# A context loop with another order of items on all engines: values singly between pairs of maxima, three of them made a batch and a half ahead

## The chip, the cores and the metric

One Trainium2 chip; the kernel runs on one of its cores. The metric is the device time of one execution in microseconds (us). Several executions of the kernel before were timed, and one was profiled. Engines: PE is TensorE (PEld its weight loads), DVE is VectorE, ACT is ScalarE, POOL is GpSimd, SP is SyncE.

## The reference

A Perceiver of six residual branches on x (16 batches of 64 tokens, 128 features). The branches are a cross attention to a context of 16 x 1601 tokens, an attention, a mixture of experts with its own attention, a linear attention (`_mhla`) twice in a block of its own, a masked attention and a quantized convolution. What matters here are the two that read the context:

```python
x = x + _L0_xattn_ref(_layernorm(x), ctx_1024, ...)     # 16 heads of 8
    k = context @ Wk + bk ; v = context @ Wv + bv
    attn = softmax(q @ k.T / sqrt(8)) ; out = (attn @ v) @ Wp + bp
...
x = x + _L1_xattn_ref(ctx_1024, _layernorm(x), ...)     # mem = ctx_1024, 8 heads of 16
    K = mem @ Wk2 ; A = softmax(K / SCALE).T @ V        # the softmax is over the 16 features of a head
```

Everything that depends on the context alone is computed in one loop over the 16 batches; the rest of the kernel follows it.

## The kernel before

The context of a batch has 1601 tokens: 12 tiles of 128 and one of 65 (`CT` = 13 tiles, `NU` = 7 pairs of tiles). A turn of the context loop handles items of several batches. An item has a letter and an index:

- T (0 to 3): PE transposes four tiles of the raw context into a bank; ACT copies them into `ctxT`.
- K (0 to 3): keys of up to 512 tokens by PE; DVE adds the bias and copies them to `kT`. B (0 to 3): POOL casts them to bf16 (`kTb`).
- V (0 to 6): PE makes values and the second attention's keys for two tiles; ACT copies them with two instructions, into `VK` and `K2`.
- M (0 to 31): PE makes rough bf16 scores of 400 tokens for one group of heads; DVE reduces them to their maximum (L481). Behind M31 DVE reduces once more (L485).
- D: PE turns the maxima, DVE writes them as `NM`. It comes once for each batch.
- S (0 to 6): PE puts minus the maxima and the exact fp32 scores of two tiles into banks 0 to 3; ACT takes the exponential of all of them (L443). Each S waits for the exponential of the S before it.
- P (0 to 6): PE multiplies the exponentials with the values into bank 4; E: ACT copies the sum out.
- F: every second batch, PE spreads numerators and denominators, DVE makes the reciprocal and the product (L500, L502).
- The second attention's softmax over the features of `K2`: X (DVE, maximum), C (POOL, subtract), Y (ACT, exponential, L463), U (POOL, four sums one after the other, L532), Z (DVE, reciprocal, L497), R (POOL, scale), G (PE, 13 pairs of products; ACT copies them). SP loads the raw context two batches ahead once G is done.
- Q (POOL): query blocks of a batch.

The order in which each engine issues its items is written out by hand as a string for each (`PE_ORDER`, `ACT_ORDER`, `DVE_ORDER`, `POOL_ORDER`, L278 to L294). `sequence` (L297) runs through a string once for each turn b from -2 to 14. `V3+1` is item V3 of batch b + 1, `S1` that of batch b. Each engine works strictly through its own list; items wait for one another by semaphores.

T, K, V, M, D, G and F share PSUM banks 5, 6 and 7 in rotation, in the order of PE's list (L309 to L311). PE waits in front of each of them until the item three places before it in this rotation has been copied out or reduced (L340 to L342); the S and P between them don't take part in the rotation. So in the list M8, M9, V4 the bank of each is that of the third rotating item before.

Ahead of the loop an opening handles batch 0's T, K, V and M; behind it a closing part finishes batch 15 and leads into the rest of the kernel.

Of the kernel before, what the change touches and what calls it, by code (L numbers as in the profile page):

```python
# [47 lines left out]
def perceiver_kernel(nc, ctx_in, early_in, late_in, vecs_in, out):  # L48
    with ExitStack() as stack:
# [55 lines left out]
        K2 = [place(CT * P).rearrange("p (t c) -> p t c", t=CT) for _ in range(2)]  # L105
# [165 lines left out]
        def norm_pool(pool, f, c):  # L271
# [4 lines left out]
            yield 0  # L276
            yield 0
        PE_ORDER = """  # L278
            V0+1 K1+1 K2+1 M2+1 M3+1 S1 M4+1 M5+1 P0 M6+1 M7+1 V1+1 M8+1 M9+1 S2 M10+1 M11+1 P1 V2+1 M12+1 M13+1
            P2 M14+1 M15+1 S3 M16+1 M17+1 G0 V3+1 M18+1 M19+1 S4 M20+1 M21+1 P3 M22+1 M23+1 V4+1 V5+1 K3+1 V6+1  # L280
            T0+2 M24+1 M25+1 S5 M26+1 M27+1 P4 M28+1 M29+1 T1+2 S6 M30+1 M31+1 P5 P6 D0+1 K0+2 T2+2 T3+2 S0+1
            M0+2 M1+2 F0
            """
        ACT_ORDER = """
            V0+1 Y0 S1 V1+1 S2 V2+1 S3 G0 V3+1 S4 V4+1 V5+1 V6+1 T0+2 S5 T1+2 S6 E0 T2+2 T3+2 S0+1
            """
        DVE_ORDER = """
            F0+-1 K1+1 K2+1 M2+1 M3+1 M4+1 M5+1 M6+1 M7+1 M8+1 M9+1 M10+1 Z0 M11+1 M12+1 M13+1 M14+1 M15+1 M16+1
            M17+1 M18+1 M19+1 M20+1 M21+1 M22+1 M23+1 K3+1 M24+1 M25+1 M26+1 M27+1 M28+1 M29+1 M30+1 M31+1 D0+1
            K0+2 X0+1 M0+2 M1+2  # L290
            """
        POOL_ORDER = """
            B1+1 U0 B2+1 R0 B3+1 Q0+2 Q1+2 B0+2 C0+1
            """  # L294
        OPENING = "TKVMQB"

# [1481 lines left out]
def build(nc, ctx_shape, out_shape):  # L1778

    def dram(name, shape, kind):  # L1780
        return nc.dram_tensor(name, shape, F32, kind=kind).ap()

    ctx_in = dram("ctx_in", ctx_shape, "ExternalInput")
    early_in = dram("early_in", (P, width(EARLY)), "ExternalInput")
    late_in = dram("late_in", (P, width(LATE)), "ExternalInput")
    vecs_in = dram("vecs_in", (P, width(VECS)), "ExternalInput")
    out = dram("out", out_shape, "ExternalOutput")
    perceiver_kernel(nc, ctx_in, early_in, late_in, vecs_in, out)
# [97 lines left out]
```

## Time and profile before

| | |
|---|---|
| median of 3 runs | 958.77 us (958.2 to 958.79) |
| profiled execution | 960.8 us, span of its instructions 958.9 us |
| busy over the span | PE 852.9 us (89%), DVE 594.8 (62%), ACT 433.3 (45%), POOL 296.2 (31%) |
| chain that ended last | PE 72%, DVE 14%, ACT 8% |
| mean granted clock of PE | 0.911 of full speed |

The profile cuts the span in 40 slices of 24 us. In the first 22 of them, which hold the context loop, PE is busy eight tenths or more and its clock is granted in full; behind them PE is busy seven to nine tenths and the granted clock varies. In timelines each row gives start and length in us, engine, line of the kernel, operation, output and input, how many instructions are merged in the row, and in brackets the idle time of the engine before it with what ended it. Matmuls overlap, and the ends in their records are modelled, so distances between starts tell more of PE than lengths do.

### The profile page before, as it was taken

Reading aid. Unit: us, or ns where it says so; the run is one execution under the profiler, and the core shown is the slowest. Engines: PE = TensorE matmul, PEld = TensorE weight load, DVE = VectorE, ACT = ScalarE, POOL = GpSimd, SP = SyncE. Lnnn points to the kernel's source line nnn. Section 1 sums busy time; section 2 is a strip of 40 time slices with the busy share of each in tenths; the row PEclk is TensorE's granted clock in tenths of the full one; section 3 lists DMA queues with packets and bytes.
Section 4 is the critical chain, followed back from the end, with each engine's and each line's share of the span. In section 5 each row is a group of like instructions: output and inputs, shape, how many; then the busy total and the mean of one; then the engine's idle time right before and its main releaser. Section 6 shows DMA issues by size and latency. Waiting matters only on the chain.

```text
span 958.9 us, 24149 instructions
## 1 busy us (share of the span) xinstructions
PE 852.9 (89%) x10741; PEld 593.8 (62%) x10743; DVE 594.8 (62%) x1117; ACT 433.3 (45%) x599; POOL 296.2 (31%) x317
## 2 busy tenths in 40 slices
PE   8999999999999999999999786878998778978753
PEld 5577667767766776677677464746545567645642
DVE  4866766776677677667766635464586454354576
ACT  3556666565666566565656343204110122213343
POOL 4324523542453255235324234243001000042100
PEclk9999999999999999999999797778899687689865
DMA  8011011001101110110110000000000000000000
GB/s 323 1 37 36 3 36 36 31 7 37 36 1 36 37 36 3 36 36 2 36 36 2 2 1 1 3 1 3 1 0 1 1 1 1 1 1 2 2 1 22
DMA packets 4375, 21.26 MB, mean 22 GB/s; under 512 B 672, under 2 KB 1712, under 8 KB 4144
## 3 DMA queue, kind: packets, MB, share of 16 engines
q1 hardware_dynamic: 4272, 19.72, 5.7%
q8 instruction: 85, 1.39, 0.6%
q14 instruction: 18, 0.15, 0.0%
HBM read 19.19 MB, written 0.52 MB: 21 GB/s over the span
## 4 chain that ended last, share of the span: by engine, by line
PE 72%; DVE 14%; ACT 8%; issue 3%; POOL 2%; another core or an unknown queue 0%; DVEq 0%; ACTq 0%; POOLq 0%
PE PS L358 9%; PE PS L404 9%; PE PS L391 8%; PE PS L413 5%; PE PS L368 5%; PE PS L352 5%; PE PS L225 3%; ACT arena L443 3%; PE PS L386 2%; PE PS L681 2%; PE PS L1022 2%; PE PS L335 2%; PE PS L873 2%; DVE mx L481 2%; PE PS L422 1%
## 5 line engine op out<-in xcount | busy, mean ns | idle before, releaser
L481 DVE TENSOR_REDUCE mx<-PS 128x1 f32<-128x400 f32 (+1 forms) x480 | 252.0, 567 | 107.5 <-PE PS L368 103.6
L443 ACT ACTIVATE arena<-PS 128x2048 f32<-128x2048 f32 (+1 forms) x112 | 196.4, 1754 | 111.3 <-PE PS L391 111.3
L391 PE MATMUL PS<-Qz,kT 32*128 32x256 f32 (+1 forms) x1664 | 121.1, 376 | 0.0
L404 PE MATMUL PS<-arena 128*32 128x192 f32 (+3 forms) x3328 | 114.4, 277 | 0.1
L358 PE MATMUL PS<-early,arena 128*128 128x256 f32 (+1 forms) x416 | 112.6, 396 | 0.0
L404 PEld LDWEIGHTS PS<-arena 128*32 128x32 f32 (+1 forms) x3328 | 82.8, 110 | 41.7 <-issue 25.4
L391 PEld LDWEIGHTS PS<-Qz,kT 32*128 32x128 f32 (+1 forms) x1664 | 95.8, 182 | 1.4
L274 POOL TENSOR_TENSOR rstd<-rstd,vecs 128x4 f32<-128x4 f32 x22 | 22.7, 1038 | 238.3 <-DVE rstd L259 238.3
L368 PE MATMUL PS<-kTb,Qzb 32*128 32x400 bf16 (+1 forms) x480 | 89.8, 334 | 0.9 <-ACT arena L452 0.5
L358 PEld LDWEIGHTS PS<-early,arena 128*128 128x128 f32 (+1 forms) x416 | 69.5, 185 | 16.7 <-DVE mx L481 5.4
L532 POOL TENSOR_TENSOR arena<-arena 128x832 f32<-128x832 f32 (+2 forms) x48 | 56.8, 1183 | 20.6 <-ACT arena L463 18.1
L368 PEld LDWEIGHTS PS<-kTb,Qzb 32*128 32x128 bf16 x480 | 32.1, 91 | 49.1 <-issue 27.3
L451 ACT ACTIVATE arena<-PS 128x256 f32<-128x256 f32 (+1 forms) x112 | 41.2, 368 | 45.5 <-PE PS L358 44.9
L516 POOL TENSOR_TENSOR idle<-vecs 128x1 f32<-128x1 f32 x64 | 12.4, 194 | 158.7 <-DVE kT L475 157.5
L475 DVE TENSOR_SCALAR kT<-PS,vecs 128x512 f32<-128x512 f32 (+1 forms) x60 | 38.1, 634 | 34.8 <-PE PS L352 33.2
L386 PE MATMUL PS<-NM,ones_b 32*128 32x512 bf16 (+1 forms) x448 | 54.5, 370 | 3.0 <-ACT arena L443 0.7
L522 POOL TENSOR_TENSOR arena<-arena,KM 128x1664 f32<-128x1664 f32 x16 | 48.4, 3027 | 24.4 <-DVE KM L493 24.4
L352 PE MATMUL PS<-arena,early 128*128 128x512 f32 (+1 forms) x128 | 53.7, 520 | 0.0
L538 POOL TENSOR_TENSOR arena<-arena,KS 128x1664 f32<-128x1664 f32 x16 | 48.4, 3028 | 14.9 <-DVE KS L497 14.9
L799 POOL TENSOR_SCALAR arena<-SQ,vecs 128x512 f32<-128x512 f32 x24 | 41.1, 1729 | 33.5 <-ACT SQ L709 20.0
L413 PEld LDWEIGHTS PS<-arena 128*128 128x128 f32 (+1 forms) x416 | 47.6, 192 | 6.2 <-DVE mx L481 5.8
L413 PE MATMUL PS<-arena 128*128 128x128 f32 (+1 forms) x416 | 50.7, 279 | 0.9
(294 smaller groups left out, 1303.7 us busy)
## 6 DMA issues: line engine op xcount, KB each, us to landing
arena<-ctx_in SPq DMA_DIRECT2D x16, 768.0 KB
late<-late_in SPq DMA_DIRECT2D x1, 4941.0 KB, 18.3
early<-early_in SPq DMA_DIRECT2D x1, 960.0 KB, 5.2
arena<-ctx_in SPq DMA_DIRECT2D x16, 32.5 KB
out<-arena SPq DMA_DIRECT2D x2, 256.0 KB, 2.0
vecs<-vecs_in SPq DMA_DIRECT2D x1, 35.5 KB, 4.9
```

Source lines behind the costliest of these rows:

```text
L352: pe.matmul(J[:, 0:c.stop - c.start], W["x0_Wk"], ctxT[:, c], start=True, stop=True)\
L358: mm = pe.matmul(J[0:r, (t % 2) * 256:(t % 2) * 256 + 256], ctxT[:, t * P:t * P + r], W["x0_WvK2"], start=True, stop=True)
L368: pe.matmul(J[:, 0:c.stop - c.start], Qzb[h, 2 * pair:2 * pair + 2, :], kTb[h, c], start=True, stop=True).then_inc(s["m_done"], 1)
L386: pe.matmul(PS[0:r, g, 0:256 * len(ts)].rearrange("p (t c) -> p t c", c=256), ones_b[h, 0:r], minus, start=True, stop=False, skip_group_ch ...
L391: mm = pe.matmul(PS[0:r, g, (t % 2) * 256:(t % 2) * 256 + 256], kT[mpar][h, t * P:t * P + r], Qz[mpar][h, :, :], start=False, stop=True, s ...
L404: mm = pe.matmul(PV[32 * g:32 * g + 32, c0:c1], VK[mpar][0:r, t, 40 * g + w0:40 * g + w0 + 32], p[0:r, g, (t % 2) * 256 + c0:(t % 2) * 256 ...
L413: mm = pe.matmul(J[:, 0:P], raw[mpar][0:r, t, :], K2[mpar][0:r, t, :], start=(t == 0), stop=(t == CT - 1))
L443: act.activation(PR[(mpar + i) % 2][0:r, :, 0:256 * len(ts)], PS[0:r, 0:4, 0:256 * len(ts)], ACT.Exp).then_inc(s["exp_done"], 1)
L481: dve.tensor_reduce(mx[:, g, pair, chunk:chunk + 1], J[:, 0:c.stop - c.start], AX_X, ALU.max)\
L522: pool.tensor_tensor(k2, k2, spread_k2(KM), ALU.subtract).then_inc(s["k2_centred"], 1)
L532: pool.tensor_tensor(new, half[:, :, :, 0:n], half[:, :, :, n:2 * n], ALU.add).then_inc(s["k2_sum"], 1)
L538: pool.tensor_tensor(k2, k2, spread_k2(KS), ALU.mult).then_inc(s["sk_ready"], 1)
```

## The change

Only the four strings are rewritten. The items and what each does are the same.

- PE: the turn begins with S1 instead of V0. V0, V1 and V2 of batch b + 2 stand at the end of the turn, around D, with K0, T1 and T2; K1, K2 and M2, M3 of batch b + 2 come at the end too, behind S0. V3 to V6 of batch b + 1 stand singly between pairs of M. F of the batch before comes inside the turn, behind V4.
- ACT: T3, S1, Y0, V3, S2 instead of V0, Y0, S1, V1, S2 at the start of the turn; the other copies follow PE's order.
- DVE: F0 of the batch before moves from the start of the turn to the place behind M9 and Z0; Z0 moves from behind M10 to behind M9. K1, K2, M2 and M3 move to the end.
- POOL: B1 moves to the end of the turn before.

```diff
--- before.py
+++ after.py
@@ -276,21 +276,21 @@
             yield 0
             yield 0
         PE_ORDER = """
-            V0+1 K1+1 K2+1 M2+1 M3+1 S1 M4+1 M5+1 P0 M6+1 M7+1 V1+1 M8+1 M9+1 S2 M10+1 M11+1 P1 V2+1 M12+1 M13+1
-            P2 M14+1 M15+1 S3 M16+1 M17+1 G0 V3+1 M18+1 M19+1 S4 M20+1 M21+1 P3 M22+1 M23+1 V4+1 V5+1 K3+1 V6+1
-            T0+2 M24+1 M25+1 S5 M26+1 M27+1 P4 M28+1 M29+1 T1+2 S6 M30+1 M31+1 P5 P6 D0+1 K0+2 T2+2 T3+2 S0+1
-            M0+2 M1+2 F0
+            S1 M4+1 M5+1 P0 V3+1 M6+1 M7+1 S2 M8+1 M9+1 V4+1 F0+-1 P1 M10+1 M11+1 S3 M12+1 M13+1 V5+1 P2 M14+1
+            M15+1 S4 M16+1 M17+1 G0 M18+1 M19+1 P3 M20+1 M21+1 S5 K3+1 M22+1 M23+1 P4 M24+1 M25+1 V6+1 S6 M26+1
+            M27+1 P5 M28+1 M29+1 T0+2 P6 M30+1 M31+1 V0+2 K0+2 T1+2 T2+2 D0+1 V1+2 V2+2 M0+2 M1+2 S0+1 M2+2 M3+2
+            K1+2 K2+2 T3+2
             """
         ACT_ORDER = """
-            V0+1 Y0 S1 V1+1 S2 V2+1 S3 G0 V3+1 S4 V4+1 V5+1 V6+1 T0+2 S5 T1+2 S6 E0 T2+2 T3+2 S0+1
+            T3+1 S1 Y0 V3+1 S2 V4+1 S3 V5+1 S4 G0 S5 V6+1 S6 T0+2 E0 V0+2 T1+2 T2+2 V1+2 V2+2 S0+1
             """
         DVE_ORDER = """
-            F0+-1 K1+1 K2+1 M2+1 M3+1 M4+1 M5+1 M6+1 M7+1 M8+1 M9+1 M10+1 Z0 M11+1 M12+1 M13+1 M14+1 M15+1 M16+1
-            M17+1 M18+1 M19+1 M20+1 M21+1 M22+1 M23+1 K3+1 M24+1 M25+1 M26+1 M27+1 M28+1 M29+1 M30+1 M31+1 D0+1
-            K0+2 X0+1 M0+2 M1+2
+            M4+1 M5+1 M6+1 M7+1 M8+1 M9+1 Z0 F0+-1 M10+1 M11+1 M12+1 M13+1 M14+1 M15+1 M16+1 M17+1 M18+1 M19+1
+            M20+1 M21+1 K3+1 M22+1 M23+1 M24+1 M25+1 M26+1 M27+1 M28+1 M29+1 M30+1 M31+1 K0+2 D0+1 X0+1 M0+2
+            M1+2 M2+2 M3+2 K1+2 K2+2
             """
         POOL_ORDER = """
-            B1+1 U0 B2+1 R0 B3+1 Q0+2 Q1+2 B0+2 C0+1
+            B2+1 U0 R0 B3+1 Q0+2 Q1+2 B0+2 C0+1 B1+2
             """
         OPENING = "TKVMQB"
```

## Rows read from the trace of the kernel before

**Rows 1.** Window view, core 0: PE, PEld, DVE, ACT, POOL busy, clock, DMA.

```profile
35.30:67.90 32.60, 32.24 (x446) 22.56 (x446) 22.30 (x40) 20.15 (x28) 13.84 (x17) 1.00 0.08 27
```

**Rows 2.** Line L372, D: duration min/median/max in ns, first and last start.

```profile
L372 PE MATMUL PS<-ident_b,Mx x16: 229/230/230, 35.3 to 534.1; 128*128 128x128 bf16 x16
```

**Rows 3.** Timeline of PE, a turn without F: start, us, instruction, times.

```profile
35.27 0.23 PE L372 MATMUL PS<-ident_b,Mx 128*128 128x128 bf16 x1 [0.65 <-DVE Mx L1743]
...
36.90 0.39 PE L386 MATMUL PS<-NM,ones_b 32*128 32x512 bf16 x4
...
38.18 0.34 PE L368 MATMUL PS<-kTb,Qzb 32*128 32x401 bf16 x2
...
41.51 0.39 PE L368 MATMUL PS<-kTb,Qzb 32*128 32x401 bf16 x2
41.56 0.55 PE L386 MATMUL PS<-NM,ones_b 32*128 32x512 bf16 x4
...
42.66 0.58 PE L368 MATMUL PS<-kTb,Qzb 32*128 32x401 bf16 x2
43.17 1.08 PE L404 MATMUL PS<-arena 128*32 128x192 f32 x32
44.18 0.34 PE L368 MATMUL PS<-kTb,Qzb 32*128 32x401 bf16 x2
44.45 1.13 PE L358 MATMUL PS<-early,arena 128*128 128x256 f32 x4
45.52 0.49 PE L368 MATMUL PS<-kTb,Qzb 32*128 32x400 bf16 x2
...
55.11 1.03 PE L358 MATMUL PS<-early,arena 128*128 128x256 f32 x4
56.07 0.34 PE L368 MATMUL PS<-kTb,Qzb 32*128 32x400 bf16 x2
...
64.70 0.66 PE L335 MATMUL PS<-early,arena 128*128 128x128 f32 x4
65.48 0.30 PE L386 MATMUL PS<-NM,ones_b 32*65 32x256 bf16 x4
...
67.94 0.23 PE L372 MATMUL PS<-ident_b,Mx 128*128 128x128 bf16 x1
```

**Rows 4.** Timeline of ACT, the same turn.

```profile
38.23 1.88 ACT L443 ACTIVATE arena<-PS 128x2048 f32<-128x2048 f32 x1 [0.57 <-PE PS L391]
...
40.27 0.39 ACT L452 ACTIVATE arena<-PS 128x256 f32<-128x256 f32 x1
42.19 1.59 ACT L463 ACTIVATE arena<-arena 128x1664 f32<-128x1664 f32 x1 [1.53 <-POOL arena L522]
```

**Rows 5.** Timeline of POOL, the same turn: U0.

```profile
43.86 3.69 POOL L532 TENSOR_TENSOR arena<-arena 128x832 f32<-128x832 f32 x3 [1.00 <-ACT arena L463]
47.63 0.38 POOL L532 TENSOR_TENSOR KS<-arena 128x104 f32<-128x104 f32 x1
```

**Rows 6.** Timeline of DVE, the same turn: Z0 and the maximum behind it.

```profile
48.05 0.80 DVE L497 RECIPROCAL KS<-KS 128x104 f32<-128x104 f32 x1 [0.28 <-POOL KS L532]
48.77 0.51 DVE L481 TENSOR_REDUCE mx<-PS 128x1 f32<-128x400 f32 x1
```

**Rows 7.** Timeline of PE, another turn: F.

```profile
303.56 1.95 PE L422 MATMUL PS<-E,Sel 128*32 128x128 f32 x64
```

**Rows 8.** Timeline of DVE, the same: F0.

```profile
305.58 0.96 DVE L500 RECIPROCAL Frec<-PS 128x128 f32<-128x128 f32 x1 [0.47 <-PE PS L422]
306.57 0.29 DVE L502 TENSOR_TENSOR OT<-PS,Frec 128x128 f32<-128x128 f32 x1
```

**Rows 9.** Window view of the part behind the loop, columns as in rows 1.

```profile
562.00:564.00 2.00, 0.98 (x18) 0.82 (x11) 0.00 (x0) 1.16 (x1) 1.18 (x2) 1.00 0.00 0
587.00:589.00 2.00, 0.29 (x1) 0.10 (x1) 1.69 (x3) 0.00 (x0) 0.45 (x1) 0.66 0.00 0
542.00:544.00 2.00, 2.00 (x22) 2.00 (x22) 0.00 (x0) 0.00 (x0) 0.00 (x0) 0.50 0.00 0
```

## The prediction

> **What bounds the kernel now.** I first read the page's slices: TensorE (PE) is 90% busy or more through the first half of the span, and thinner after it. The window view of one turn of the context loop says the same closer up: PE is busy 32.24 of 32.60 us at full clock, while VectorE (DVE) and ScalarE (ACT) each have some 10 us to spare [rows 1]. The change lies in this loop alone. Its turns are counted by D, one matmul for each batch: sixteen of them run from 35.3 to 534.1 us [rows 2], so 15 turns take 498.8 us. A turn without item F takes 67.94 - 35.27 = 32.67 us [rows 3]. F falls to 7 of the 15, so these take (498.8 - 8 x 32.67) / 7 = 33.9 us.
>
> In [rows 3] the reader is to see the price of each PE item as the distance from its start to the next one's start: P 1.01 (43.17 to 44.18), a pair of M between other items 0.27 (44.18 to 44.45), V 1.07 (44.45 to 45.52) or 0.96 where a pair and an S follow (55.11 to 56.07), S behind something other than M 1.28 (36.90 to 38.18), a pair and the S right behind it together 1.15 (41.51 to 42.66).
>
> PE waits little. The pair from 42.66 took 0.51 instead of 0.27, since a bank was not yet reduced by DVE; the T from 64.70 took 0.78 instead of about 0.60, since S6 stood behind the exponential of S5. These are the first and the last of six such places in the turn; the four between, worked the same way, are 0.16, 0.22, 0.13 and 0.14, and all six make 1.07 us. So the items by themselves take 32.67 - 1.07 = 31.6 us, and no order of the same items gains more than 15 x 1.07 = 16 us unless items get cheaper beside new neighbours.
>
> **What the change does to PE's own work.** No instruction is added or removed and no shape changes. In both orders five of the seven S stand right behind a pair, which is the cheap form. I take 31.6 us for the new turn as well. New neighbours that no row shows (V before P, T before P, V before S6) I bound by the two prices of V, 0.96 and 1.07: 0.1 each way at about three places, so 0.3 us a turn either way.
>
> **What it does to the waits.** Two things decide: the ring of three banks, where each of T, K, V, M, D, G, F waits until the item three before it has been copied out, and each engine's fixed order, in which a waiting instruction holds all that is behind it. I walked the new order from the start of S1 (0) to V5.
>
> When PE arrives, if nothing holds it: S1 1.28, M4 M5 0.27, P0 1.01, V3 0.96, M6 M7 with S2 1.15, M8 M9 0.27, V4 1.07, P1 1.01, M10 M11 with S3 1.15, M12 M13 0.27: V5 is due at 8.4, M13 at 8.3.
>
> What holds it: the new ACT order has Y0, the exponential over all 13 tiles of K2, behind S1; before it stood ahead of S1. S1's exponential starts 1.33 after S1's first matmul (36.90 to 38.23, [rows 3, 4]) and takes 1.88, so it ends at 3.2; Y0 takes 1.59 and ends at 4.8 [rows 4]. Then GpSimd (POOL) makes the four sums of U0: they started 0.08 after Y0's end (42.19 + 1.59 = 43.78 to 43.86), and the last ended at 47.63 + 0.38 = 48.01, that is 4.23 after Y0's end [rows 4, 5]. So U0 ends at 9.0. Then DVE's Z0 starts 0.04 later, at 48.05 in the row, and the maximum behind it starts 0.72 after that [rows 5, 6]. The new DVE order puts Z0 behind M9, **ahead of F0 and M10**. So M10's maximum starts at 9.0 + 0.04 + 0.72 = 9.8, ends 0.5 later at 10.3, and M11's at 10.8 [rows 6]. M13 needs M10's bank and V5 needs M11's. V5 starts at 10.8 instead of 8.4: **a wait of 2.4 us** in every turn, split between M13 and V5. Queued behind Z0 on DVE are F0 and all maxima from M10 on; PE waits for them by the ring. In the kernel before the same Z0 held DVE only 0.28 us [rows 6], because Y0 came as soon as POOL's C0 was through.
>
> With F: PE is due 1.9 later (F's record is 1.95, [rows 7]), at 10.3. On DVE, F0 stands between Z0 and M10: its reciprocal and product take 306.57 + 0.29 - 305.58 = 1.28 [rows 8]. M10 ends at 9.76 + 1.28 + 0.5 = 11.5, M11 at 12.0: the wait is 1.7 us.
>
> V3's copy is late too: on ACT it stands behind Y0, so it ends not before 4.8 + 0.4 and at the latest at 4.8 + 2 x 0.39 = 5.6 [rows 4], while M8, which takes V3's bank, is due at 4.7. This wait of 0.5 to 0.9 us lies inside the 2.4, because M10's maximum is held until 9.8 either way. Priced alone it is nothing; if the Z0 wait were absent, it would count.
>
> Elsewhere I let what the old waits of 1.07 show stand as the upper bound and 0 as the lower, and take 0.5: K1 behind M1's maximum (held by X0), G behind M15's, M23, and M0 behind POOL's cast of B0, each at most 0.2. The raw loads are issued by SP when G is done, and the next T0 follows G at about the old distance, so no load becomes late.
>
> **The sum.** A turn without F: 31.6 + 2.4 + 0.5 = 34.5 (+1.8). With F: 31.6 + 1.9 + 1.7 + 0.5 = 35.7 (+1.8). Fifteen turns: 15 x 1.8 = 27. At the last turn nothing that covers the tail of the maxima is left between M31 and D; in the opening the same tail cost 0.65 of idle beside two transposes [rows 3], so I add 1.2 for that end, and nothing for the opening, where V0, K0 and T2 only stand ahead of D instead of behind it. Together +28.5. The tail of the kernel starts from the same D and X0 and keeps its length. The profiled execution took 960.8 us with a span of 958.9, so its span goes to 987.4; the runs' median is 958.77, 0.2% under the profiled one, and I forecast **987.3 us** for it.
>
> The bounds for each turn: neighbours 0.3 either way, other waits 0 to 1.07 instead of 0.5, the Z0 chain 0.1: +1.0 to +2.7, so 975 to 1000 us.
>
> **The rivals.**
> 1. *The clock falls.* PE now stands mostly idle for about 2.4 us in each turn. Granted clock and idle time in the tail: in 562 to 564 PE was busy 0.98 of 2 us at 1.00, in 587 to 589 busy 0.29 at 0.66, and in 542 to 544 it worked without a gap at 0.50, as in the next three such stretches, after a longer pause [rows 9]. My stretch (a pair in 2.4 us, between dense matmuls) lies between the first two. Eight us at the lower of the two levels, 1.2 GHz, lose about 4 us, so one fall a turn would add 60: up to 1047 us. The page "TensorE: Matmul & The Clock Gate" of the Trainium skill, section "HAM oscillation — how this bites in real kernels", describes loops that pay such a fall in every round. By that rule the time would be this rival's; no row of the loop before can decide it, since PE hardly paused there. Chance 0.06.
> 2. *Not slower: the chain Y0, U0, Z0 doesn't end last.* Then M8's wait would have to go too, and a turn would be 31.6 + 0.5 = 32.1 (-0.6), with F 34.0 (+0.1): -4.1 and the 1.2 of the end, about 956 us, or 948 without the other waits. It decides at one point: U0's sums would have to be done by 6.6 us after S1 instead of 9.0, that is in 1.8 us. For it speaks that spans on POOL are rough; against it, that U0 is enclosed by ACT's end (43.78) and DVE's start (48.05), both sharp [rows 4, 6]. Chance 0.06, half of it within 0.2%.
> 3. *Only V3's copy counts* (Z0 not last, M8 still held 0.5 to 0.9): 31.6 + 0.7 + 0.5 = 32.8, with F 34.7: +7.6, some 966 us. Chance 0.05.
> 4. *The change doesn't do what it says*: V0, V1, V2 a batch and a half ahead only move, and if the waits merely change places, the time stays. That is included in 2.
> 5. Further waits that I have not seen, over 1000 us: 0.05.
>
> **How the numbers follow.** The forecast has 0.78. The range 970 to 1002 takes its whole span and a little on both sides. Differences under 0.2% can't be told from none here. Faster 0.03, same 0.03, slower 0.94.
>
> **What would show it.** In the new trace: an idle time of about 2 us on DVE ahead of the reciprocal Z0, released by POOL's last sum, in all 15 turns; PE waiting for the maximum M10 and then M11; distances from D to D of about 34.5 and 35.7; V3's copy right behind Y0 on ACT; granted clock 1.00 through the loop. It would be wrong if Z0 starts without a wait, if U0's sums shrink when DVE stands still, or if the clock drops inside the loop.

## The result and the profile after

The changed kernel took 999.64 us (median of 4 runs, 999.26 to 1001.31) against 958.78 us (four runs of the kernel before, one of which took 970.93). The ratio of the two on record is 1.0391, with the interval 1.0351 to 1.0431; the medians alone give 1.0426. The forecast was 987.3 us, +28.5; measured are +40.9. The profiled execution took 1001.31 us with a span of 999.2, so 40.3 more than the span before.

The line of D comes first, as in [rows 2], from the source view of the kernel after:

```profile
L372 PE MATMUL PS<-ident_b,Mx x16: 216/229/230, 43.5 to 572.0; 128*128 128x128 bf16 x16
```

The sixteen D now run from 43.47 to 571.96. That splits the 40.3 us into three: ahead of the first D 43.47 - 35.27 = 8.2, from the first to the last 528.5 - 498.8 = 29.7, behind the last 427.2 - 424.8 = 2.4. From D to D it is 34.7 to 34.8 without F (32.6 to 32.7 before) and 36.0 with F (34.0 before). The last turn, which has no next batch to prepare, takes 34.1 (33.8 before).

The loop first. The window view, columns as in [rows 1], over all fifteen turns of the kernel after:

```profile
43.50:572.00 528.50, 505.31 (x7123) 351.13 (x7120) 343.10 (x613) 304.13 (x417) 205.61 (x239) 1.00 0.07 24
```

PE is busy 505.31 of 528.50, 95.6%; the turn of [rows 1] had 98.9%. The clock stands at 1.00 throughout: the loop lost its time by waiting. Where it waits is seen in the timeline of PE of the kernel after, from an S1 to the V5 behind it (columns as in [rows 3]):

```profile
49.10 0.39 PE L386 MATMUL PS<-NM,ones_b 32*128 32x512 bf16 x4
...
54.40 0.34 PE L368 MATMUL PS<-kTb,Qzb 32*128 32x400 bf16 x2 [0.45 <-ACT arena L452]
...
59.34 0.34 PE L368 MATMUL PS<-kTb,Qzb 32*128 32x400 bf16 x1 [1.17 <-DVE mx L481]
59.81 0.70 PE L358 MATMUL PS<-early,arena 128*128 128x256 f32 x2
```

From S1 (49.10) to V5 (59.81) are 10.71 us; 10.8 was forecast, 8.4 without a hold. M8 waits 0.45 for V3's copy (L452), M13 waits 1.17 for the maximum of M10, and V5 starts 0.47 behind M13. In a turn with F the same view has S1 and V5 at:

```profile
118.68 0.40 PE L386 MATMUL PS<-NM,ones_b 32*128 32x512 bf16 x4
...
130.58 1.13 PE L358 MATMUL PS<-early,arena 128*128 128x256 f32 x4
```

That is 11.90; 12.0 was forecast, 10.3 without a hold. Why the maximum is late stands in the same view for ACT, POOL and DVE, of a later turn without F:

```profile
299.48 1.58 ACT L463 ACTIVATE arena<-arena 128x1664 f32<-128x1664 f32 x1
300.96 0.38 ACT L451 ACTIVATE arena<-PS 128x256 f32<-128x256 f32 x1
```

```profile
301.14 3.70 POOL L532 TENSOR_TENSOR arena<-arena 128x832 f32<-128x832 f32 x3 [3.15 <-ACT arena L463]
304.92 0.37 POOL L532 TENSOR_TENSOR KS<-arena 128x104 f32<-128x104 f32 x1
```

```profile
305.32 0.80 DVE L497 RECIPROCAL KS<-KS 128x104 f32<-128x104 f32 x1 [2.23 <-POOL KS L532]
306.04 1.95 DVE L481 TENSOR_REDUCE mx<-PS 128x1 f32<-128x400 f32 x4
```

The chain reads Y0 (299.48), U0 (301.14 to 305.29), Z0 (305.32), M10's maximum (306.04). POOL stood idle 3.15 us until Y0 came, DVE 2.23 us until U0 was done, and the four maxima behind Z0 then run without a gap. V3's copy (300.96) stands right behind Y0. The source view of line L497, Z0, says that it is so in every turn:

```profile
its engine sat idle before it (us, times) until:
  POOL KS L532: 33.4, 15
```

In the kernel before, the same view puts 2.2 us in 8 places there.

At the end of the loop the last D waits 1.42 for the tail of the maxima, as a row of the PE timeline of the kernel after shows:

```profile
571.96 0.22 PE L372 MATMUL PS<-ident_b,Mx 128*128 128x128 bf16 x1 [1.42 <-DVE Mx L485]
```

Ahead of the loop two things happen. The window view of the kernel after, well ahead of any instruction that the change moves, and around the first D:

```profile
12.00:16.00 4.00, 4.00 (x17) 2.96 (x18) 0.86 (x9) 1.72 (x4) 1.04 (x1) 0.58 0.85 366
16.00:20.00 4.00, 4.00 (x16) 3.24 (x16) 0.85 (x2) 0.60 (x2) 1.73 (x3) 0.57 1.10 474
...
40.00:44.00 4.00, 4.00 (x14) 2.58 (x14) 1.02 (x2) 1.59 (x4) 0.19 (x1) 0.58 0.00 0
```

In the kernel before all three stretches stood at 1.00. And the timeline of PE ahead of the first D:

```profile
37.74 0.66 PE L335 MATMUL PS<-early,arena 128*128 128x128 f32 x4
39.09 1.29 PE L358 MATMUL PS<-early,arena 128*128 128x256 f32 x4 [0.69 <-ACT arena L436]
40.17 1.91 PE L352 MATMUL PS<-arena,early 128*128 128x512 f32 x2
41.88 1.75 PE L335 MATMUL PS<-early,arena 128*128 128x128 f32 x8
43.47 0.22 PE L372 MATMUL PS<-ident_b,Mx 128*128 128x128 bf16 x1
```

V0 (39.09) reads what T0's copy on ACT has written; with T0 directly ahead of it, it waits 0.69 us, and what follows runs at the lower clock level: V0 and K0 and two transposes, 4.38 us up to D.

### The profile page after: what moved, and what is told of

It reads as the page before. It is cut to its first block, busy times and chain, and to the rows that moved or that the text cites. A ratio compares the mean times of both kernels' runs of the same rounds, so it can differ in the third digit from the quotient of the medians.

```text
span 999.2 us, 24150 instructions
## 1 busy us (share of the span) xinstructions
PE 878.9 (88%) x10743; PEld 604.2 (60%) x10743; DVE 595.7 (60%) x1117; ACT 429.8 (43%) x599; POOL 296.4 (30%) x317
## 4 chain that ended last, share of the span: by engine, by line
PE 61%; DVE 17%; ACT 10%; POOL 8%; issue 3%; DVEq 0%; ACTq 0%; POOLq 0%
PE PS L404 7%; PE PS L358 7%; POOL arena L532 5%; PE PS L352 5%; PE PS L413 5%; PE PS L391 5%; PE PS L368 4%; DVE mx L481 3%; ACT arena L443 3%; PE PS L225 3%; PE PS L681 3%; ACT arena L463 2%; PE PS L335 2%; PE PS L1022 2%; PE PS L386 2%
## 5 line engine op out<-in xcount | busy, mean ns | idle before, releaser
L358 PE MATMUL PS<-early,arena 128*128 128x256 f32 (+1 forms) x416 | 115.1, 402 | 3.4 <-ACT arena L436 0.7
L532 POOL TENSOR_TENSOR arena<-arena 128x832 f32<-128x832 f32 (+2 forms) x48 | 56.7, 1180 | 58.3 <-ACT arena L463 55.8
L368 PEld LDWEIGHTS PS<-kTb,Qzb 32*128 32x128 bf16 x480 | 27.4, 91 | 57.7 <-DVE mx L481 18.1
L352 PE MATMUL PS<-arena,early 128*128 128x512 f32 (+1 forms) x128 | 57.3, 550 | 0.0
L538 POOL TENSOR_TENSOR arena<-arena,KS 128x1664 f32<-128x1664 f32 x16 | 48.4, 3025 | 18.6 <-DVE KS L497 18.6
L386 PE MATMUL PS<-NM,ones_b 32*128 32x512 bf16 (+1 forms) x448 | 52.5, 372 | 0.5 <-DVE NM L489 0.5
L799 POOL TENSOR_SCALAR arena<-SQ,vecs 128x512 f32<-128x512 f32 x24 | 41.1, 1727 | 32.5 <-ACT SQ L709 19.5
## 6 DMA issues: line engine op xcount, KB each, us to landing
arena<-ctx_in SPq DMA_DIRECT2D x16, 32.5 KB
```

The lines of the kernel that those rows point to most:

```text
L352: pe.matmul(J[:, 0:c.stop - c.start], W["x0_Wk"], ctxT[:, c], start=True, stop=True)\
L358: mm = pe.matmul(J[0:r, (t % 2) * 256:(t % 2) * 256 + 256], ctxT[:, t * P:t * P + r], W["x0_WvK2"], start=True, stop=True)
L368: pe.matmul(J[:, 0:c.stop - c.start], Qzb[h, 2 * pair:2 * pair + 2, :], kTb[h, c], start=True, stop=True).then_inc(s["m_done"], 1)
L386: pe.matmul(PS[0:r, g, 0:256 * len(ts)].rearrange("p (t c) -> p t c", c=256), ones_b[h, 0:r], minus, start=True, stop=False, skip_group_ch ...
L532: pool.tensor_tensor(new, half[:, :, :, 0:n], half[:, :, :, n:2 * n], ALU.add).then_inc(s["k2_sum"], 1)
L538: pool.tensor_tensor(k2, k2, spread_k2(KS), ALU.mult).then_inc(s["sk_ready"], 1)
```

## The experiments

The theory: Y0 behind S1 on ACT delays Y0, U0, Z0 and with it the maxima from M10 on, and that alone makes the turn 2 us longer. Its rivals: V3's copy behind Y0 counts by itself; Z0's place on DVE is to blame rather than Y0's on ACT; the rest of the new order costs time of its own; the opening's loss comes from the order.

**E1: only Y0 goes back ahead of S1.**

```diff
 ACT_ORDER
-  T3+1 S1 Y0 V3+1 S2 V4+1 ...
+  T3+1 Y0 S1 V3+1 S2 V4+1 ...
```

> The changed kernel with one move on ScalarE: Y0 ahead of S1 again (T3 Y0 S1 V3 S2). Theory (the chain Y0, U0, Z0 behind S1's exponential holds the maximum M10 and so M13 and V5): Y0 can start about 6 us after D, when C0 is through, the sums end 4.2 us after it, and Z0 starts without a wait of more than 0.3 us; a turn without F takes about 32.4 us instead of 34.8, one with F about 34.3 instead of 36.0, so the kernel about 968 us. Rival (only V3's late copy, 0.5 to 0.9 us a turn, counts): about 988 us. Rival (new neighbours or the clock, not this place in the order, cost the time): 998 to 1001 us.

It took 968.65 us, a ratio of 1.0041 (1.0012 to 1.0069) to the kernel before on the same chip. The turns became 32.6 without F and 34.4 with F, the loop 500.6 us. The timeline of this run, first POOL, then DVE, then PE:

```profile
80.20 3.70 POOL L532 TENSOR_TENSOR arena<-arena 128x832 f32<-128x832 f32 x3 [0.27 <-ACT arena L463]
```

```profile
84.38 0.80 DVE L497 RECIPROCAL KS<-KS 128x104 f32<-128x104 f32 x1
```

```profile
78.31 0.40 PE L386 MATMUL PS<-NM,ones_b 32*128 32x512 bf16 x4
...
86.85 1.13 PE L358 MATMUL PS<-early,arena 128*128 128x256 f32 x4
```

POOL waits 0.27 instead of 3.15, Z0 starts without a wait, and from S1 to V5 it is 8.54 instead of 10.71. The place of one token on one engine carries 528.5 - 500.6 = 27.9 us of the loop's 29.7. The rest of the new order costs 1.8 in the loop (turns without F are as long as before, those with F 0.4 longer, the last one 1.1 shorter) and 4.6 ahead of it, where the first D stands at 39.88 instead of 35.27.

**E2: Y0 stays late; Z0 goes behind M13's maximum on DVE.**

```diff
 DVE_ORDER
-  ... M8+1 M9+1 Z0 F0+-1 M10+1 M11+1 M12+1 M13+1 M14+1 ...
+  ... M8+1 M9+1 F0+-1 M10+1 M11+1 M12+1 M13+1 Z0 M14+1 ...
```

> The changed kernel with one move on VectorE: Z0 behind M13 instead of ahead of F0 and M10; ScalarE's order as changed, so Y0 and the sums are as late as before. Theory: the waits of M13 and V5 go, M8's wait for V3's copy (measured 0.45 beyond its price in the changed kernel) stays and now counts; a turn without F loses 1.5 to 2.0 us, one with F 0.9 to 1.3, so about 977 to 984 us. Rival (only V3's copy counts): no change, 999 to 1000 us.

It took 997.54 us, ratio 1.036 (1.0303 to 1.0418): no gain worth the name, a miss. The turns are 34.65 and 36.4. The timeline of this run, POOL, DVE and PE:

```profile
91.44 0.37 POOL L532 TENSOR_TENSOR KS<-arena 128x104 f32<-128x104 f32 x1
93.89 3.02 POOL L538 TENSOR_TENSOR arena<-arena,KS 128x1664 f32<-128x1664 f32 x1 [2.07 <-DVE KS L497]
```

```profile
93.01 0.79 DVE L497 RECIPROCAL KS<-KS 128x104 f32<-128x104 f32 x1
```

```profile
91.63 0.33 PE L368 MATMUL PS<-kTb,Qzb 32*128 32x400 bf16 x2
92.02 1.13 PE L358 MATMUL PS<-early,arena 128*128 128x256 f32 x4
...
97.06 2.13 PE L413 MATMUL PS<-arena 128*128 128x128 f32 x17 [1.53 <-POOL arena L538]
```

M13 and V5 no longer wait (91.63 and 92.02). But U0 is done at 91.81, Z0 now comes at 93.01, R0 (L538) waits 2.07 for it, and G waits 1.53 for R0. The stall was moved from V5 to G. So with Y0 late, neither place of Z0 on DVE helps: where Z0 comes early, the maxima wait behind it; where it comes late, G does. A place between the two was not run. Of G's 1.53 some 1.2 is Z0 standing behind M13's maximum although the sums were done (91.81 to 93.01), so such a place might give a part back; that stays open.

**E3: Y0 stays behind S1, but V3's copy goes ahead of it.**

```diff
 ACT_ORDER
-  T3+1 S1 Y0 V3+1 S2 V4+1 ...
+  T3+1 S1 V3+1 Y0 S2 V4+1 ...
```

> The changed kernel with one move on ScalarE: V3's copy ahead of Y0 (T3 S1 V3 Y0 S2). Theory: M8 no longer waits, but Y0 starts some 1.2 us later, since V3 is made only 3.7 us after S1's start, and with it U0, Z0, M10 and V5: every turn grows by about 1.2 us, the kernel to about 1018 us. Rival (V3's late copy is what costs): every turn gets 0.5 to 0.9 us shorter, about 988 us.

It took 1031.6 us, ratio 1.0703 (1.0641 to 1.0764), more than either theory said. M8's wait is gone, Y0 is later still, and DVE is idle 59.3 us ahead of Z0 in 15 turns instead of 33.4. PE's wait now comes in one piece, and the clock follows. Timeline of PE in this run, then the window view:

```profile
89.27 0.33 PE L368 MATMUL PS<-kTb,Qzb 32*128 32x400 bf16 x1
91.91 0.34 PE L368 MATMUL PS<-kTb,Qzb 32*128 32x400 bf16 x1 [2.31 <-DVE mx L481]
92.38 1.85 PE L358 MATMUL PS<-early,arena 128*128 128x256 f32 x4
```

```profile
89.00:91.00 2.00, 0.60 (x11) 0.13 (x5) 0.38 (x1) 1.49 (x1) 1.43 (x3) 1.00 0.00 0
...
93.00:95.00 2.00, 2.00 (x19) 1.02 (x22) 0.29 (x1) 0.66 (x2) 1.52 (x1) 0.50 0.00 0
```

After 2.31 us of standing still, the V that takes 1.13 elsewhere takes 1.85, and the stretch from 93 to 95 is granted 0.50, the lower level (1.2 GHz). The mean over the whole loop is 0.97; it is below 1.00 in ten of the fifteen turns. A turn without F in which the clock held takes 35.7 to 35.8, 1.0 longer than in the changed kernel, and Y0 starts 4.08 behind S1 (80.69 to 84.77) instead of 3.11 (49.10 to 52.21): the turn grew by Y0's delay, close to the 1.2 expected. The other half of the 31.2 us that the loop grew stands in the turns with a fall. So V3's copy by itself was no cost; its 0.45 lay inside the wait for Z0, and to put it first only delayed the chain.

**E4: the kernel before, with only Y0 moved behind S1.**

```diff
 ACT_ORDER (of the kernel before)
-  V0+1 Y0 S1 V1+1 S2 V2+1 ...
+  V0+1 S1 Y0 V1+1 S2 V2+1 ...
```

> The kernel before with that part of the change alone that puts Y0 behind S1 on ScalarE (V0 S1 Y0 V1 S2); all other orders as before. Theory: Z0 on VectorE, there behind M10, has to wait about 2.5 us for the sums, M11 to M13 stand behind it, and PE waits 2.0 to 2.5 us more in every turn: about 990 to 996 us, nearly all of the change's loss. Rival (the loss comes from the new order on PE, not from Y0's place): 957 to 962 us.

It took 1022.79 us, ratio 1.0629 (1.0568 to 1.069): the same mechanism, larger than expected. DVE is idle 40.6 us ahead of Z0 in 15 turns. In the timeline of this run, DVE and PE:

```profile
202.01 0.80 DVE L497 RECIPROCAL KS<-KS 128x104 f32<-128x104 f32 x1 [2.71 <-POOL KS L532]
```

```profile
203.30 0.34 PE L368 MATMUL PS<-kTb,Qzb 32*128 32x400 bf16 x1 [2.27 <-DVE mx L481]
```

Here too the wait is one piece, of 2.25 to 2.27 us in every one of the 15 turns. The clock falls behind it in 11 of them (loop mean 0.97) and holds in 4. The window view of this run, two turns without F, and the wait in the second of them:

```profile
39.65:76.37 36.72, 34.15 (x447) 23.73 (x447) 22.27 (x40) 20.06 (x28) 13.87 (x17) 0.95 0.07 24
76.37:111.57 35.20, 32.58 (x452) 22.64 (x447) 22.27 (x40) 20.40 (x28) 13.69 (x17) 1.00 0.08 25
```

```profile
92.96 0.34 PE L368 MATMUL PS<-kTb,Qzb 32*128 32x400 bf16 x1 [2.26 <-DVE mx L481]
```

Where the clock fell the turn took 36.7, where it held 35.2: one fall costs about 1.5 us, 11 of them some 16 of the 56.7 us that the loop grew. The wait alone makes a turn 2.6 to 2.8 longer than before. Y0 behind S1 is dear in the old order as well, without any value moved. In the changed kernel the waits come as 0.45, 1.17 and some smaller ones, and the clock stays at 1.00 in all 15 turns. What makes the clock fall in one turn and hold in another behind the same wait, no run here settles.

**E7 and E8: the changed kernel and the kernel before again, nothing edited, on one chip.** They are to tell whether the clock ahead of and behind the loop belongs to the order.

> The changed kernel once more, beside the kernel before on the same chip. Of its 40.9 us, the loop (first D to last D) holds 29.7 by the trace; the rest is the opening (first D 8.2 us later, of which 2.7 is work moved ahead of D) and 2.4 behind the loop. Theory: the loop's share is fixed by the order and comes again within 1 us; the 4.2 us lost between 12 and 20 us of the opening, where the granted clock was low although both kernels run the same instructions there, belong to the single execution and not to the order, so they may be there or not. Rival: they come from the change, and are there in every execution of it and in none of the kernel before.

> The kernel before, one profiled look. Theory: the loop takes 498.8 us again within 1 us; if the execution is one of the longer ones (966 instead of 958.5 us were seen), the difference stands in the opening and behind the loop, at a lower granted clock, and not in the loop. Rival: the loop itself is longer in such executions.

The changed kernel took 995.62 us, a ratio of 1.0337 (1.0286 to 1.0389) here. Its loop is 528.4 us again, its first D comes at 39.67 instead of 43.47, with a clock of 1.00 from 12 to 20 us. The kernel before, in a single execution, took 968.07 us: its loop is 498.85 again, but its first D comes at 39.85 instead of 35.27. The window view of that run of the kernel before:

```profile
12.00:16.00 4.00, 4.00 (x19) 3.20 (x20) 0.86 (x9) 2.07 (x4) 1.04 (x1) 0.67 0.87 376
16.00:20.00 4.00, 4.00 (x14) 3.10 (x14) 0.85 (x2) 0.60 (x1) 1.73 (x3) 0.50 1.10 474
```

So either order meets the lower clock there in some executions, for about 4 us, and 2.6 us come behind the loop of this run (427.4 against 424.8). Over the ten profiled executions of all kernels here the part behind the loop took 423.5 (E1, the new order) to 427.4 (E8, the old one), and 17 executions of the kernel before on the chip of E7 took 954.87 to 967.9. Both losses are the execution's, not the change's. Without them the change costs what this run of the changed kernel shows against the profile before: 4.4 us ahead of the first D and 29.6 in the loop, 34.0 together.

**E5: E1, and K3 away from behind S5.** On PE, and likewise on DVE:

```diff
 PE_ORDER
-  ... G0 M18+1 M19+1 P3 M20+1 M21+1 S5 K3+1 M22+1 M23+1 ...
+  ... G0 K3+1 M18+1 M19+1 P3 M20+1 M21+1 S5 M22+1 M23+1 ...
```

> The changed kernel with Y0 ahead of S1 and K3 moved from behind S5 to behind G on PE and VectorE. Theory (a new neighbour costs: an S with a pair of M behind it takes 1.09 us, S5 with K3 behind it 1.34, and K3 there 0.36 instead of 0.17): a turn gets 0.3 us shorter than with Y0 ahead alone, 32.3 without F and 34.1 with it, so the loop about 496 us instead of 500.6. Rival (the longer S5 is a wait for a bank or for the exponential, which goes elsewhere): 500 to 501 us.

It took 965.93 us in a single execution, loop 499.4, turns 32.5 and 34.4: 0.1 us a turn less than E1, where more was expected. The timeline of PE, first of the changed kernel, then of this run:

```profile
315.04 0.55 PE L386 MATMUL PS<-NM,ones_b 32*128 32x512 bf16 x4
...
316.38 0.44 PE L352 MATMUL PS<-arena,early 128*128 128x65 f32 x2
316.75 0.34 PE L368 MATMUL PS<-kTb,Qzb 32*128 32x400 bf16 x2
```

```profile
93.11 0.33 PE L352 MATMUL PS<-arena,early 128*128 128x65 f32 x2
93.37 0.60 PE L368 MATMUL PS<-kTb,Qzb 32*128 32x400 bf16 x2
93.91 1.08 PE L404 MATMUL PS<-arena 128*32 128x192 f32 x32
...
94.93 0.55 PE L386 MATMUL PS<-NM,ones_b 32*128 32x512 bf16 x4
...
96.02 0.33 PE L368 MATMUL PS<-kTb,Qzb 32*128 32x400 bf16 x2
```

With K3 behind it S5 takes 316.38 - 315.04 = 1.34 and K3 0.37, together 1.71. With a pair behind it S5 takes 1.09, and K3 behind G takes 0.26: 1.35. The rows put the neighbours' price at 0.36 us. But the pair M18 M19 now takes 0.54 instead of 0.27, since M19, now the third item behind G in the ring, needs G's bank, and most of the gain is gone.

**E6: E5, with POOL's B0 ahead of Q1, and T1 directly behind T0 in the opening alone.**

```diff
 POOL_ORDER
-  ... B3+1 Q0+2 Q1+2 B0+2 C0+1 B1+2
+  ... B3+1 Q0+2 B0+2 Q1+2 C0+1 B1+2
 def sequence(order):
     for b in range(-2, NB - 1):
+        tokens = order.split()
+        if b == -1 and "T1+2" in tokens:
+            tokens.remove("T1+2")
+            tokens.insert(tokens.index("T0+2") + 1, "T1+2")
```

> As the run with K3 behind G, and two moves more: on GpSimd B0 ahead of Q1, so that M0 and M1 need not wait for the cast behind D (0.2 us a turn), and in the opening T1 directly behind T0 on PE and ScalarE, so that V0 does not stand still for T0's copy (0.7 us and what the clock loses by it). Theory: a turn of 32.1 and 33.9 us, the loop about 493 us, the first D at about 37.4 us instead of 39.9, and the kernel 3 to 6 us faster than the kernel before. Rival (the items are dense already and the waits go elsewhere): the same as with Y0 ahead alone, 1.004 of the kernel before.

It took 964.1 us, a ratio of 1.0021 (0.9989 to 1.0053): level with the kernel before, where 3 to 6 us less was expected. B0's move brought nothing that can be seen (loop 498.7, hoped for 493). The opening came as expected: the first D starts at 37.53. The timeline of PE of this run (its lines lie four further down, so V is L362 and D is L376):

```profile
33.93 1.09 PE L339 MATMUL PS<-early,arena 128*128 128x128 f32 x8
35.27 1.13 PE L362 MATMUL PS<-early,arena 128*128 128x256 f32 x4 [0.25 <-ACT arena L440]
...
37.53 0.22 PE L376 MATMUL PS<-ident_b,Mx 128*128 128x128 bf16 x1
```

V0's wait is 0.25 instead of 0.69, and V0 and K0 run at full clock. E5, with the clock likewise at 1.00 from 12 to 20 us, has its first D at 39.74: V0's wait and the low clock behind it cost 2.2 us. The wait of 0.69 is in all six executions with V0 right behind T0 (the changed kernel twice, E1, E2, E3, E5); the clock fell behind it in five. In E2 it held, and the PE timeline of that run has V0 and D at:

```profile
39.66 1.13 PE L358 MATMUL PS<-early,arena 128*128 128x256 f32 x4 [0.69 <-ACT arena L436]
...
42.49 0.23 PE L372 MATMUL PS<-ident_b,Mx 128*128 128x128 bf16 x1
```

That is 2.83 from V0 to D instead of 4.38 in the changed kernel, so some 1.5 of the 2.2 us are the clock's and not the wait's.

## Why the prediction was right, and where it was not

**The chain.** Right, in place and size. Z0 waits for POOL's last sum in all 15 turns (33.4 us, 2.2 a turn), M13 waits for M10's bank (1.17 in a turn without F), V5 comes 10.71 behind S1 (10.8 forecast). [rows 4 to 6] were enough to add it up. The sums did not shrink while DVE stood still: 301.14 to 305.29 is 4.15 for all four, as in [rows 5]. E1 shows that Y0's place is the cause, E4 that it is so in the old order too.

**V3's copy.** Right in place: 0.45 in the trace, a little under the 0.5 to 0.9 forecast, and nested in the larger wait. E3 takes it away, and its turns grow by all of Y0's delay.

**With F.** The pattern is right: S1 to V5 11.90 (12.0 forecast), the turn 36.0 instead of 35.7.

**The turn's floor.** This is the term that was mis-sized. The forecast kept 31.6 us, with 0.3 a turn either way for three new neighbours, all of them V or T. It left out S5 with K3 behind it, which costs 0.36 by E5's rows; E5 itself gave back only 0.1 a turn, since M19 waited instead, so that this is most of the miss is read from rows and not shown by a time. The turns are 34.8 and 36.0 instead of 34.5 and 35.7. In numbers: 29.6 us of the loop and 2.3 ahead of the first D, mostly work that moved there (E6's 37.53 - 35.27), are 31.9, against 28.5 forecast. Of these 3.4 us the end has its share with 0.2 (1.42 instead of 1.2), and the rest is 0.2 a turn on average. E1's turns bear it out: without Z0's wait the prediction's own terms give 32.1 and 34.0, and measured are 32.6 and 34.4.

**"Nothing for the opening".** Wrong. That V0, K0 and T2 only change sides of D was right, but V0 right behind T0 has nothing left that covers T0's copy on ACT; it waits 0.69 us, the clock falls behind it in five executions of six, and 2.2 us are lost where it falls. In the loop P6 and a pair stand between T0 and V0; in the opening they are left out of the order. I had walked the loop's order and not the opening's.

**The comparison.** The remaining 6 us or so of the 40.3 are the execution's: 8.2 - 4.4 = 3.8 ahead of the loop, and 2.4 behind it. E8 shows the same kind of loss in the kernel before, so no step of the prediction concerns it. Without it the change costs the 34.0 us of E7 and not 40.3; the ratio in E7 is 1.0337 beside 1.0391, and the intervals of the two overlap. Why the clock differs there from one execution to the next is open.

**The rivals.** The clock did not fall in the loop of the changed kernel. It was nearer than a chance of 0.06 suggests: in E3 and E4, where a comparable loss comes in one piece, it fell in ten and eleven of fifteen turns. The Trainium skill's page "TensorE: Matmul & The Clock Gate", section "HAM oscillation — how this bites in real kernels", describes a loop that pays a fall in every round; those two runs agree for most turns (granted 0.50 behind the wait), but not for every one, and the changed kernel pays none (1.00). The rival's price of 4 us a fall was too dear: E4's turns show 1.5. That the chain doesn't end last, or that V3's copy alone counts, is refuted by E1 and E3.

**What the prediction had not looked for** is what stands behind V5. E2 shows that R0 and G wait for the same U0: with M10 to M13 let through ahead of Z0, G held the turn at nearly the same length (34.65). The forecast was not touched by it, but anyone who mends Z0's place alone runs into it.

## What to carry to other kernels

Where every engine has its own fixed order, follow each side chain that crosses engines (here ACT, POOL, DVE, then PE by its banks) from end to end through all the lists, and add up when its last link is due and when it comes: a single exponential one place later cost 28 us here, while all else that was moved in four lists cost 1.8 in the loop and 4.6 ahead of it. When a stall is to be mended, look at its source and not at the instruction that waits; moved to a later place, the same lateness met the next consumer. Walk the opening as a list of its own, since items that cover a copy in the loop may be missing there.

## What the hardware showed that was not expected

The price of a PE item depends on what stands behind it: the same S takes 1.09 us with a pair behind it and 1.34 with K3. Similar losses on PE had different consequences: 2.25 to 2.27 us in one piece, in every turn of E4, were followed by a granted clock of 0.50 in 11 turns and left it at 1.00 in 4, while 0.45 and 1.17 us in a turn of the changed kernel left it at 1.00 in all 15. Whether the one piece is what counts is not shown. And the stretch from 12 to 20 us of the changed kernel ran at 1.00 in one execution (E7) and at 0.57 to 0.58 in another, with PE busy 4.00 of every 4 us in both.
